# A four-layer attention stack on one core: the job order of a self-attention step in the last two layers

## What was changed

The jobs of a step are put in another order, and PV of the last score unit moves into the next step, behind the first score unit and the first M. DSUM stands behind M 1, DEN behind M 2, O at the end of the following step instead of two steps later, LO at the end of a step. One KV and one G go into each of eight steps, where two of each went into four; U products are spread over steps 12 to 15. The wait of the first score unit for T is moved to its last product, which alone reads the maxima.

```diff
--- before.py
+++ after.py
@@ -129,43 +129,45 @@
                 put(*job)
 
         put("SC", layer, s, 0)
-        if s >= 2:
-            put("O", layer, s - 2)
+        if nxt:
+            put("M", layer, s + 1, 0)
         if s:
+            put("PV", layer, s - 1, 3)
             put("TAKE", layer, s - 1)
         extra("start")
-        if nxt:
-            put("LO", layer, s + 1)
-            put("M", layer, s + 1, 0)
-        extra("gap0")
         put("SC", layer, s, 1)
-        put("PV", layer, s, 0)
         if nxt:
             put("M", layer, s + 1, 1)
-        extra("gap1")
         if s:
             put("DSUM", layer, s - 1)
+        put("PV", layer, s, 0)
+        extra("gap0")
         put("SC", layer, s, 2)
+        if nxt:
+            put("M", layer, s + 1, 2)
+        if s:
+            put("DEN", layer, s - 1)
         put("PV", layer, s, 1)
+        if s:
+            put("ON", layer, s - 1)
+        extra("row")
+        put("SC", layer, s, 3)
+        if nxt:
+            put("M", layer, s + 1, 3)
+        put("PV", layer, s, 2)
         if nxt:
             put("V", layer, s + 1)
-            put("M", layer, s + 1, 2)
-        extra("gap2")
-        put("SC", layer, s, 3)
-        if s:
-            put("DEN", layer, s - 1)
-        put("PV", layer, s, 2)
-        if nxt:
-            put("M", layer, s + 1, 3)
+        extra("gap1")
         if s + 2 < STEPS:
             put("QK", layer, s + 2)
+            put("HI", layer, s + 2)
         if nxt:
             put("T", layer, s + 1)
         if s + 2 < STEPS:
-            put("HI", layer, s + 2)
+            put("LO", layer, s + 2)
+        extra("gap2")
         if s:
-            put("ON", layer, s - 1)
-        put("PV", layer, s, 3)
+            put("O", layer, s - 1)
 
     def cross_step(layer, k):
 
@@ -398,6 +400,7 @@
     for layer in LAYERS:
         put("QK", layer, 1)
         put("HI", layer, 1)
+        put("LO", layer, 1)
         for s in range(STEPS):
             beside = {}
             if s == 0:
@@ -407,33 +410,32 @@
             if s == 3:
                 beside = {"gap2": [("LNT", layer, 1, 1)]}
             if s == PAIRS + 1:
-                beside = {"gap0": [("XA", layer, 0)], "gap2": [("LS", layer, 2, 0)]}
-            if 10 <= s < 14:
-                p = 2 * s - 20
-                beside = {"gap0": [("KV", layer, p)], "gap1": [("G", layer, p), ("KV", layer, p + 1)],
-                          "gap2": [("G", layer, p + 1)]}
+                beside = {"start": [("XA", layer, 0)], "gap0": [("LS", layer, 2, 0)]}
             if s == PAIRS + 2:
                 beside["start"] = [("LR", layer, 2, 0)]
-            if s == 14:
-                beside = {"gap0": [("LZ", layer, 2, 0)], "gap1": [("U", layer, 0, 0)], "gap2": [("LNT", layer, 2, 0)]}
-            if s == 15:
-                beside = {"gap1": [("U", layer, 0, 1)]}
+            if s == PAIRS + 3:
+                beside["gap0"] = [("LZ", layer, 2, 0)]
+            if 5 <= s < 5 + PAIRS:
+                beside["gap1"] = [("KV", layer, s - 5)]
+            if 6 <= s < 6 + PAIRS:
+                beside["row"] = [("G", layer, s - 6)]
+            if s >= 12:
+                beside.setdefault("gap1", []).append(("U", layer, s % 2, (s - 12) // 2))
+            if s == 13:
+                beside["gap2"] = [("LNT", layer, 2, 0)]
             self_step(layer, s, beside)
         for k in range(UNITS + 4):
             if k == UNITS:
                 put("F", layer, 0, 0)
             cross_step(layer, k)
             if k == 0:
+                put("PV", layer, STEPS - 1, 3)
                 put("TAKE", layer, STEPS - 1)
             if k == 1:
-                put("O", layer, STEPS - 2)
                 put("DSUM", layer, STEPS - 1)
             if k == 2:
-                put("U", layer, 1, 0)
                 put("DEN", layer, STEPS - 1)
                 put("ON", layer, STEPS - 1)
-            if k == 3:
-                put("U", layer, 1, 1)
             if k == 4:
                 put("O", layer, STEPS - 1)
                 put("XA", layer, 1)
@@ -1002,7 +1004,6 @@
 
             def score_pair(layer, s, u):
                 if u == 0:
-                    taken(deep.item("T", layer, s))
                     taken(deep.item("QK", layer, s))
                 if deep.st_use["SC", layer, s, u]:
                     pe.wait_ge(st2_taken, deep.st_use["SC", layer, s, u])
@@ -1010,6 +1011,8 @@
                     pe.wait_ge(work_free[2], deep.st_early)
                 keys = slice(u * P, (u + 1) * P)
                 for n in range(4):
+                    if n == 3 and u == 0:
+                        taken(deep.item("T", layer, s))
                     for h in range(2):
                         r = slice(h * HB, (h + 1) * HB)
                         left, right = ((hi2[r, s % 2, 1, keys], hi2[r, s % 2, 0, :]), (hi2[r, s % 2, 1, keys], lo2[r, s % 2, 0, :]),
```

## The computation

```python
def _block(x, context, ...):              # 16 heads of 64, inner width 1024
    x = _attn(_layernorm(x, ...), _layernorm(x, ...), a1_wq, a1_wk, a1_wv, a1_wo, a1_bo) + x
    x = _attn(_layernorm(x, ...), context, a2_wq, a2_wk, a2_wv, a2_wo, a2_bo) + x
    h = _layernorm(x, ln3_g, ln3_b) @ ff_w1 + ff_b1
    u, gate = jnp.split(h, 2, axis=-1)
    return u * jax.nn.gelu(gate, approximate=False) @ ff_w2 + ff_b2 + x

def _attn(xq, xkv, wq, wk, wv, wo, bo):
    q, k, v = xq @ wq, xkv @ wk, xkv @ wv              # split into heads
    w = jax.nn.softmax(q k^T * 64 ** -0.5, axis=-1)
    return (w v, heads joined) @ wo + bo
```

## Where the time went without the edit

| | |
|---|---|
| time, median of 3 runs | 1063.18 us (1062.79 to 1067.23) |
| profiled execution | 1061.54 us, span 1059.8 us |
| TensorE busy | 914.3 us (86%) |
| VectorE / ScalarE / GpSimd busy | 665.0 / 463.7 / 372.4 us |
| chain that ended last | PE 64%, DVE 24%, ACT 5%, issue 5% |
| granted TensorE clock, mean | 0.953 |
| 342 to 575 us (a layer's self-attention) | PE 223.81 us busy of 233.00 |

### One profiled run, no edit

How to read it: one execution, slowest core, us unless ns; L and a number is a source line. 1 busy time by engine, 2 the same in 40 slices (tenths; PEclk the granted TensorE clock), 3 DMA queues, 4 the chain that set the end, 5 groups by cost and what they waited for, 6 DMA issues and landing times.

```text
span 1059.8 us, 13854 instructions
## 1 busy us (share of the span) xinstructions
PE 914.3 (86%) x5276; PEld 548.8 (52%) x5276; DVE 665.0 (63%) x1204; ACT 463.7 (44%) x629; POOL 372.4 (35%) x264
## 2 busy tenths in 40 slices
PE   5999977678768999999999887689999999998876
PEld 2555643445334455554555686454555545456854
DVE  6777765664772766667565595446666665556953
ACT  5554553444523445444544343134445445443431
POOL 2242210000000655555344442005655544444420
PEclk9999997898987999999999998889999999999989
DMA  6000001003002000000000050000000000000000
GB/s 214 16 17 20 14 7 34 1 8 115 1 1 70 1 1 1 1 1 2 1 1 1 1 149 1 1 1 1 1 1 2 1 1 1 1 2 1 1 1 20
DMA packets 14301, 18.73 MB, mean 18 GB/s; under 512 B 1851, under 2 KB 11164, under 8 KB 14108
## 3 DMA queue, kind: packets, MB, share of 16 engines
q1 hardware_dynamic: 14236, 17.85, 5.6%
HBM read 14.58 MB, written 0.52 MB: 14 GB/s over the span
## 4 chain that ended last, share of the span: by engine, by line
PE 64%; DVE 24%; ACT 5%; issue 5%; POOL 1%; DVEq 0%; POOLq 0%; ACTq 0%
PE st L1017 11%; PE oacc L1033 11%; PE work L974 5%; PE work L991 4%; DVE mneg L1723 3%; PE work L981 3%; PE work L1295 3%; PE oacc L1054 3%; DVE mneg L1668 2%; PE oacc L1272 2%; DVE peak L1602 2%; PE work L1305 2%; PE work L1085 2%; PE oacc L1284 2%; DVE rsum L1612 2%
## 5 line engine op out<-in xcount | busy, mean ns | idle before, releaser
L1723 DVE TENSOR_REDUCE mneg<-work 128x2 f32<-128x1024 f32 x128 | 156.0, 1222 | 99.2 <-PE work L991 99.0
L1399 ACT ACTIVATE probs<-st 128x1024 f32<-128x1024 f32 x128 | 131.0, 1023 | 104.1 <-PE st L1017 104.1
L898 POOL TENSOR_TENSOR psum<-psum,probs 128x1024 f32<-128x1024 f32 x64 | 151.1, 2360 | 67.6 <-ACT probs L1399 64.3
L898 POOL TENSOR_TENSOR psum<-probs 128x1024 f32<-128x1024 f32 x32 | 76.1, 2377 | 201.6 <-ACT probs L1399 201.6
L1033 PE MATMUL oacc<-probs,v 128*64 128x512 f32 x512 | 139.4, 623 | 0.0
L909 POOL TENSOR_TENSOR x_res<-x_res,rows 128x512 f32<-128x512 f32 x20 | 25.8, 1289 | 190.8 <-DVE z L1564 184.6
L1719 DVE TENSOR_TENSOR lo<-work,hi 128x1024 fp32r<-128x1024 f32 x32 | 39.2, 1225 | 72.3 <-ACT hi L1468 72.2
L1668 DVE TENSOR_REDUCE mneg<-work 128x8 f32<-128x616 f32 (+4 forms) x55 | 51.0, 943 | 34.8 <-PE work L1208 22.2
L991 PE MATMUL work<-hi 64*128 64x512 f32 x256 | 65.1, 504 | 6.4 <-DVE lo L1719 4.7
L1457 ACT ACTIVATE probs<-work 77x1024 f32<-77x1024 f32 (+3 forms) x50 | 46.1, 927 | 44.9 <-PE work L1244 44.8
L974 PE MATMUL work<-hT,wa 128*128 128x512 f32 x128 | 63.9, 622 | 1.3 <-DVE rden L1593 1.0
(11 more groups left out here) (226 smaller groups left out, 1898.5 us busy)
## 6 DMA issues: line engine op xcount, KB each, us to landing
kp<-k SPq DMA_DIRECT2D x32, 64.0 KB, 2.0
wa<-wts_in SPq DMA_DIRECT2D x2, 832.0 KB, 6.3
wb<-wts_in SPq DMA_DIRECT2D x1, 1344.0 KB, 11.6
rows<-rows_in SPq DMA_DIRECT2D x1, 896.0 KB, 6.6
w_l3m<-wts_in SPq DMA_DIRECT2D x1, 768.0 KB, 4.4
w_l2m<-wts_in SPq DMA_DIRECT2D x1, 768.0 KB, 4.3
ks<-k SPq DMA_DIRECT2D x32, 19.5 KB, 1.8
x_res<-x_in SPq DMA_DIRECT2D x2, 256.0 KB, 4.1
```

Of the source, the lines that this page charges most:

```text
L898: pool.tensor_tensor(total, one, probs2[:, u], ALU.add).then_inc(pair_added, 1)
L1399: act.activation(probs2[:, u], st[:, :, :], ACT.Exp, scale=HB ** -0.5).then_inc(st2_taken, 1)
L1723: dve.tensor_reduce(mneg[:, u, 0:HB + 1:HB], w[:, :, :], AX.X, ALU.max, negate=True).then_inc(work_free[it.slot], 1)
```

## Timing with the edit

The edit cost 4.4% of the run time.

The changed kernel took 1110.16 us (median of 4 runs, 1107.68 to 1112.74) against 1063.35 us before: a ratio of 1.0438, 95% interval 1.0414 to 1.0462. It is 46.8 us slower, where 1072 us had been forecast.

A forecast was written before the change was run, and what follows sets the result against it. TensorE was taken to bound the self-attention steps: 1063 us less 28 us of gains plus 39 us of pauses at the denominators' product gave 1074 us, set at 1072 us, range 1048 to 1098 us.

The forecast's parts named there:

- the wait in a plain step: At the denominators' product: TensorE stands still about 1.4 us per step, as DSUM takes 4.1 us against 2.7 us of cover.
- the count of 28 equal pauses of 1.4 us, 39 us: At the denominators' product: TensorE, its queue in order, stands still about 1.4 us in each of 28 steps, costing 39 us.
- the scores, values, maxima row and low parts otherwise keep their cover: Rest of the self-attention step: no wait beyond the one at the denominators' product was claimed; no separate size given.
- a gain of 6 us from moving the late norm's transposes and fold products: Late transposes and U products: moved off the place where a pause was followed by clock 0.62, gaining 6 us.
- the clock: TensorE's clock: pauses of 1.4 us could lower it in part of the steps, stretching the range upwards; no separate size.
- the gain of fewer changes of tiling: Plain steps on TensorE: 12 changes of tiling become 9, about 0.1 us each, gaining 10 us over 32 steps.
- 7 us and not 12: Context keys and folds: no interrupted row groups or waits for reductions, some sixteen changes fewer per layer, gaining 12 us.
- The forecast gain of 28 us: Whole new order: 10 us from plain steps, 12 us from context keys and folds, 6 us from transposes and U products.

## Afterwards

### Why the prediction was right in its direction and wrong in its size

**The main cause: TensorE stands still at the denominators' product, behind a sum that VectorE delivers late.** The changed kernel is 46.8 us slower, and waits 54.0 us in 28 pauses where the kernel before had none. Moving two pieces of VectorE's work (the sum of the denominators ahead of the first maximum's reduction, the root of the norm behind the values' product) and nothing of TensorE's order made it 1053.0 us, 10 us faster than the kernel before in the same runs. Moving the denominators' product ahead in the old order, and nothing else, made that 1109.1 us. The new order of TensorE is therefore not by itself what loses.

**Right: the wait in a plain step.** From durations in the trace before, the prediction took VectorE to need 1.4 us longer to the end of the sum than TensorE to the product that reads it. The pause measured 1.46 us on average in 24 steps, 35 us in all (54.0 less four pauses of 4.74).

**Wrong: the count of 28 equal pauses of 1.4 us, 39 us.** This term measured 54.0 us. In four steps the pause was 4.7 us, 19 us in all, since the root of the norm stood on VectorE between the first and the second maximum's reduction. The step of the prediction that failed is "the scores, values, maxima row and low parts otherwise keep their cover": the jobs of the norm were not looked at. The place "start" kept its name, but low parts and the first maxima product had moved ahead of it, and where VectorE's twelve small operations formerly ran ahead of the step's first reduction, they now ran between the first and the second, where an addition of GpSimd held the last of them for 2.3 us instead of 0.16. Of the 3.3 us by which these pauses exceed the others, 2.1 us is this hold. Moved behind the values' product alone, the root gave back 17.9 us; with the sum moved ahead of the first reduction alone, the kernel gained 28.5 us; together they gave 57.2 us, more than the 46.4 us of the two, partly because with the sum moved alone the root's pauses grew from 4.7 to 5.9 us.

**Wrong: a gain of 6 us from moving the late norm's transposes and fold products.** Behind the turned maxima, the transpose needs the work buffer that the low parts hold, and TensorE waited 2.03 us each time, 8.1 us in all over four times. With the transpose put ahead of the next queries and keys as well as both pieces of VectorE's work moved, the kernel took 1044.3 us, 8.7 us less than without. In the two self-attentions alone it took 11.7 us less, since the stretches of about 3 us at clock 0.50 behind the four waits went too.

**Where the time over the forecast lies.** The prediction's sum was 1074 us, of which 39 us were pauses at the denominators' product and 28 us were taken off as gains; 1110 us were measured. Of the 36 us between, 15 us are more pauses at that product (54 for 39) and 14 us the norm's transposes (8.1 us of waiting for 6 us of gain). The other 7 us are smaller gains elsewhere and the clock together.

**Left as a possibility: the clock.** The prediction named it for the range only, as a cost of pauses of 1.4 us. Behind one of the 4.7 us pauses the granted clock was 0.55 and 0.60 over 8 us, and the mean fell from 0.953 to 0.936; with both pieces of VectorE's work moved it was 0.950. The pauses of 1.46 us in plain steps did not lower it. The changed kernel's stretch from 371 to 520 us has eight pauses of about that length and is at 1.00 throughout (columns: length, busy us of TensorE, its weight loads, VectorE, ScalarE and GpSimd, clock, DMA):

```profile
371.00:520.00 149.00, 129.31 (x778) 69.86 (x774) 89.31 (x107) 66.87 (x92) 75.27 (x36) 1.00 0.00 1
```

How much of the 46.8 us is the clock's cannot be split off cleanly.

**Nearly right: the gain of fewer changes of tiling.** About 0.1 us per change was forecast, three fewer per step. With the sum moved, a plain step took 13.97 us instead of 14.33 us, 0.12 us per change if the whole difference is theirs. The price is not the same everywhere: with the denominators' product moved behind the last score unit, which adds two changes, a plain step took 14.5 us, 0.27 us for each. The Trainium skill ("TensorEngine Tiling (Array Packing)", section "Key Properties") says that a change of the tiling mode drains TensorE. The trace agrees so far as a product in another tiling starts 0.32 us behind the one before it, and one in the same tiling 0.23 us. A step with one context key product and one fold took about 15.57 us with the sum moved, 1.6 us over a plain one, where two of each had cost 4.1 us. That saves 0.45 us for each of 16, 7 us and not 12. The forecast gain of 28 us was too high: of the new order, 18.4 us were measured with all three waits mended (sum, root and transpose moved), and folds still waited 10.1 us for reductions there.

### What to carry to other kernels

When jobs of a shared list are put in another order for one engine, work through every other engine's order too: measure, from the trace before, how long the slowest engine needs from one fixed point to the value that the reordered product reads, and count what stands between them on the waiting engine. Do it also for the few steps with additional work (norms here), since a place that keeps its name can get other neighbours. If such a wait is found, move the producer's work in its own engine's order before giving up the consumer's.

### What the runs showed of the hardware

A small operation of VectorE can last as long as GpSimd's. The 128x4 operation of the norm's root takes 0.16 us by itself and took 2.29 us when GpSimd's addition had begun 0.09 us before it; the two ended within 0.02 us (517.13 and 517.11). The transpose of 128x1024 in SBUF that ran beside the next addition kept its 1.23 us. The Trainium skill ("SBUF — State Buffer", section "SBUF: two separate sides") says that VectorE operations with two SBUF inputs, or in a performance mode that takes two ports, share a port pair with GpSimd, which the one that starts first holds for the whole instruction. The trace agrees: the operation has two inputs in SBUF, started second and ended with the addition. With the denominators' sum put ahead of the first maximum's reduction, two operations of this kind were held in one root, 2.24 and 2.25 us.

Longer pauses of TensorE were often followed by a lower clock. Pauses of 1.46 us in every plain step left it at 1.00. In the old order with the denominators' product moved ahead, pauses of 1.88 us came with steps of 16.4 and 17.9 us in turn, and windows with and behind one showed 0.90 and 0.68. A pause of 4.74 us was followed by 0.55 and 0.60. The length alone does not decide: of the four pauses of 2.03 us at the norm's transposes, two in the changed kernel were followed by 1.00 (over 408 to 412 and 800 to 804 us) and two by 0.58 and 0.57 (588 to 592 and 981 to 985 us), and with the sum and the root moved all four by 0.50 or 0.51 over 3 us.
